# A transformer layer with spline weights: plain fp32 projections, spline products from 32-row groups, and a new order

## The diff under test

The projections (queries and keys, values, output) multiply plain fp32 operands, unsplit. The taps are multiplied in plain fp32 from the 32 rows of their matrix where they lie (gate, up and the two halves of down each have 32 of the 128 rows), two chunks in one step, into two PSUM banks; the splitting and stacking of taps is gone, and so are the splits of projection weights, of the transposed normalised rows and of the heads. The gate uses Silu on ScalarE in place of a tanh on ScalarE and a product on VectorE. The warming products ahead of the first step become 9 "heat" steps of three products at places along the list; "pace" steps are waits alone. The host arranges weights by partition and joins points and powers. The transfers of points 0 and rows are issued first, then x in halves.

```diff
 ORDER = { "sync": """
-        x.0.0 wqk.0.0 points.0.0 ident.0.0 x.1.0 wqk.0.1 rows.0.0 mask.0.0 over.0.0 points.0.1 stack.0.0 wv.0.0
-        qk_rows.0.0 wo.0.0 over.0.1 qk_rows.0.1 stack.0.1 qk_rows.1.0 turned.0.0 maxima.0.0 over_down.0.1 qk_rows.1.1
+        points.0.0 rows.0.0 x.0.0 x.0.1 x.1.0 x.1.1 ident.0.0 wqk.0.0 over.0.0 wqk.0.1 mask.0.0 points.0.1 qk_rows.0.0
+        qk_rows.0.1 over.0.1 qk_rows.1.0 wv.0.0 maxima.0.0 over_down.0.1 over_down.0.0 qk_rows.1.1 maxima.0.1
...
     "vector": """
-        stats1.0.0 raw_low.0.0 taps.0.0 norm1.0.0 stats1.1.0 turn1.0.0 raw_low.0.1 norm1.1.0 fill.0.0 qk.0.0 turn1.1.0
+        taps.0.0 fill.0.0 stats1.0.0 norm1.0.0 stats1.1.0 norm1.1.0 qk.0.0 pieces_low.0.0 qk.0.1 taps.0.1 qk.1.0
...
     "tensor": """
-        warm.0.0 warm.0.1 warm.0.2 warm.0.3 turn1.0.0 qk.0.0 turn1.1.0 qk.0.1 jumps.0.0 pieces.0.0 qk.1.0 qk.1.1
-        scores1.0.0 jumps.0.1 scores1.0.1 pieces.0.1 scores1.0.2 scores1.0.3 v.0.0 scores1.0.4 scores1.0.5 maxima.0.0
+        pace.0.0 jumps.0.0 pieces.0.0 turn1.0.0 heat.0.2 qk.0.0 qk.0.1 turn1.1.0 qk.1.0 scores1.0.0 qk.1.1 scores1.0.1
+        scores1.0.2 jumps.0.1 scores1.0.3 pieces.0.1 scores1.0.4 scores1.0.5 maxima.0.0 scores1.0.6 heat.0.4 heat.0.3
...
-        def points_of(u):
+        def points_of(u, part):
             m, c, w = chunk(u)
-            return min(u // 2, 3), TAP3[:, m, c:c + w]
+            rows, k = slice(32 * m, 32 * m + 32), (2 * (u // 2) if u < GATE_UP else 0) + part
+            return ROWS[rows, k * 128:(k + 1) * 128], TAPS[rows, 0, c:c + w]
...
-                    nc.scalar.activation(GU[:, n % 2, :], bank(what, t, n), ACT.Tanh, scale=0.5).then_inc(tanh_done, 1)
+                    nc.scalar.activation(GU[:, n % 2, :], bank(what, t, n), ACT.Silu).then_inc(silu_done, 1)
...
-                elif what == "gate":
-                    gu = GU[:, n % 2, :]
-                    dve.wait_ge(tanh_done, nth("gate", t, n))
-                    stt(out=gu, in0=gu, scalar=1.0, in1=bank(what, t, n), op0=ALU.add, op1=ALU.mult).then_inc(ga_done, 1)
...
+            def plain_rows(b, act, w):
+                for j in range(2):
+                    for k in range(KB):
+                        i = mm(b[:, j * D:(j + 1) * D], act[:, k, j * 128:(j + 1) * 128], w[:, k, :],
+                               start=j == 0 and k == 0, stop=False, skip_group_check=True)
+                return i
...
-                if what == "warm":
-                    if n == 0:
-                        pe.wait_ge(heat_filled, 1)
+                if what in ("warm", "heat"):
+                    pe.wait_ge(heat_filled, 1)
                     until_empty((what, t, n))
-                    for i in range(6):
+                    for i in range(6 if what == "warm" else 3):
                         mm(bk[:, 0:S], HEAT[:, 0:128], HEAT[:], start=True, stop=True)
-                elif what in ("jumps", "pieces"):
-                    kind, taps = points_of(n)
...
-                    pe.wait_ge(stacked[0 if n < 2 else 1], 3 * DMA)
...
-                    i = mm(bk[:, 0:chunk(n)[2]], ROWR[:, kind, part, :], taps, start=True, stop=True)
+                elif what == "pace":
+                    pe.wait_ge(*((x_loaded[0][0], DMA), (x_loaded[0][1], DMA), (mean_done[0], 1), (rstd_done[0], 1))[n])
+                elif what in TWINS:
+                    part = TWINS.index(what)
+                    pe.wait_ge(tapped, 1 if n < 1 else 2)
+                    pe.wait_ge(rows_loaded, 2 * DMA)
+                    until_empty((what, t, n))
+                    for u in (2 * n, 2 * n + 1):
+                        i = mm(chunk_bank(what, u), *points_of(u, part), start=True, stop=True)
                     i.then_inc((wj_made, ws_made)[part], 1)
...
                 elif what == "qk":
-                    pe.wait_ge(zt_low, nth("turn1", t, 0))
-                    pe.wait_ge(raw_low[n], 1)
+                    pe.wait_ge(zt_done, nth("turn1", t, 0))
+                    pe.wait_ge(wqk_loaded[n], DMA)
                     until_empty((what, t, n))
-                    columns(bk, (2 * n * 128, 2 * n * 128 + 128), WQKh, WQKl, ZT[t], qk_made)
+                    for j in range(2):
+                        for k in range(KB):
+                            i = mm(bk[:, j * S:(j + 1) * S], WQK[:, n, k, j * 128:(j + 1) * 128], ZT[t][:, k, :],
+                                   start=j == 0 and k == 0, stop=False, skip_group_check=True)
+                    i.then_inc(qk_made, 1)
...
                 elif what == "wo":
-                    pe.wait_ge(on_low[t][1], 1)
-                    pe.wait_ge(on_low[t][0], 1)
-                    pe.wait_ge(raw_low[3], 1)
+                    pe.wait_ge(ot_turned, nth("heads", t, 1))
+                    pe.wait_ge(wo_loaded, DMA)
```

More of the change, by code:

```diff
@@ L204, in spline_tables @@
     p = PLACE
[L205 to L212, removed]
+    rows = np.zeros((4, 32, 3, 2, 128))
+    rows[:2] = moments
+    rows[2:, :, 0, 0] = jump_at(p, 0).T
+    rows[2:, :, 0, 1] = piece(p, 0).T
+    powers = np.zeros((4, 8, POWERS, INTER))
     for j in range(POWERS):
-        powers[:, j] = PSI_OF ** j
+        powers[:, :, j] = (PSI_OF ** j)[:, None]
     over_down = np.maximum(PSI[None, DOWN.reshape(-1)] + p[:, None] * STEP, 0.0) ** 2
@@ L217, in spline_tables @@
     return [np.ascontiguousarray(t, dtype=np.float32) for t in (
-        rows, powers.reshape(128, INTER), over, over_down, turned.reshape(128, -1))]
-PARTS = {"turn1": 1, "qk": 2, "v": 1, "scores1": 8, "maxima": 2, "scores2": 8, "select": 8, "av": NG, "heads": 2, "heads_high": 2,
+        rows.reshape(128, -1), powers.reshape(128, INTER), over, over_down, turned.reshape(128, -1))]
+PARTS = {"heat": 60, "pace": 4, "turn1": 1, "qk": 2, "v": 1, "scores1": 8, "maxima": 2, "scores2": 8, "select": 8, "av": NG, "heads": 2, "heads_high": 2,
@@ L223 @@
          "wo": 1, "turn2": 1, "moments": 2, "gate": 4, "up": 4, "inner_high": 4, "down": 4, "y": 2, "stats1": 1, "norm1": 1, "stats2": 1, "norm2": 1,
[L224 removed]
+         "taps": 2, "jumps": 5, "pieces": 5}
 ORDER = {
     "sync": """
[L241 to L242 removed]
@@ L245 @@
     "gpsimd": """
[L246 to L250, removed]
@@ L251 @@
-    "scalar": """
[L252 to L260, removed]
@@ L261 @@
-    "vector": """
-        stats1.0.0 raw_low.0.0 taps.0.0 norm1.0.0 stats1.1.0 turn1.0.0 raw_low.0.1 norm1.1.0 fill.0.0 qk.0.0 turn1.1.0
[L263 to L270, removed]
@@ L271 @@
-    "tensor": """
-        warm.0.0 warm.0.1 warm.0.2 warm.0.3 turn1.0.0 qk.0.0 turn1.1.0 qk.0.1 jumps.0.0 pieces.0.0 qk.1.0 qk.1.1
-        scores1.0.0 jumps.0.1 scores1.0.1 pieces.0.1 scores1.0.2 scores1.0.3 v.0.0 scores1.0.4 scores1.0.5 maxima.0.0
[L274 to L281, removed]
+        fill.0.0 fill.0.1 stats1.0.0 stats1.1.0 fill.1.0 pieces.0.0 pieces.0.1 fill.1.1 pieces.0.2 pieces.0.3
@@ new lines @@
+        pieces_low.0.1 select.0.0 select.0.1 select.0.2 pieces_low.0.2 pieces_low.0.3 pieces.0.6 pieces.0.7 select.0.3
+        pieces_low.0.4 pieces_low.0.5 select.0.4 select.0.5 select.0.6 select.0.7 select.1.0 select.1.1 select.1.2
+        select.1.3 down_low.0.0 stats2.0.0 select.1.4 select.1.5 select.1.6 select.1.7 stats2.1.0 inner_low.0.1
+        down_low.0.1 down_low.0.2 down_low.0.3 inner_low.0.2 inner_low.0.3 inner_low.1.0 inner_low.1.1 inner_low.1.2""",
+    "scalar": """
+        spline_out.0.0 turn1.0.0 qk.0.0 spline_out.0.1 pieces.0.0 turn1.1.0 qk.0.1 qk.1.0 pieces.0.1 qk.1.1
+        spline_out.0.2 spline_out.0.3 maxima.0.0 pieces.0.2 scores2.0.0 pieces.0.3 scores2.0.1 v.0.0 scores2.0.2
+        maxima.0.1 pieces.0.4 scores2.0.3 spline_out.0.6 spline_out.0.7 scores2.0.4 maxima.1.0 pieces.0.5 v.1.0
+        scores2.0.5 scores2.0.6 scores2.0.7 scores2.1.0 turned_high.0.0 scores2.1.1 maxima.1.1 down_high.0.0
+        scores2.1.2 scores2.1.3 scores2.1.4 scores2.1.5 scores2.1.6 turn2.0.0 scores2.1.7 moments.0.0 gate.0.0
+        down_high.0.1 moments.0.1 down_high.0.2 gate.0.1 inner_high.0.0 inner_high.0.1 turn2.1.0 gate.0.2 gate.0.3
+        moments.1.0 inner_high.0.2 down_high.0.3 inner_high.0.3 moments.1.1 gate.1.0 inner_high.1.0 gate.1.1
+        inner_high.1.1 gate.1.2 gate.1.3 inner_high.1.2 inner_high.1.3""",
@@ new lines @@
+    "vector": """
+        taps.0.0 fill.0.0 stats1.0.0 norm1.0.0 stats1.1.0 norm1.1.0 qk.0.0 pieces_low.0.0 qk.0.1 taps.0.1 qk.1.0
+        scores1.0.0 scores1.0.1 qk.1.1 scores1.0.2 scores1.0.3 scores1.0.4 scores1.0.5 scores1.0.6 pieces.0.4
+        pieces.0.5 scores1.0.7 scores1.1.0 av.0.0 scores1.1.1 scores1.1.2 scores1.1.3 scores1.1.4 scores1.1.5
+        pieces.0.8 pieces.0.9 scores1.1.6 scores1.1.7 av.0.1 av.0.2 heads.0.0 av.0.3 heads.0.1 wo.0.0 stats2.0.0
+        norm2.0.0 av.1.0 turn2.0.0 av.1.1 heads.1.0 av.1.2 moments.0.0 av.1.3 heads.1.1 up.0.0 moments.0.1 wo.1.0
+        stats2.1.0 up.0.1 norm2.1.0 inner_low.0.0 turn2.1.0 up.0.2 up.0.3 moments.1.0 moments.1.1 up.1.0 up.1.1 up.1.2
+        up.1.3 y.0.0 inner_low.1.3 y.0.1 y.1.0 y.1.1""",
```

(128 more changed lines are left out.)

127 lines of the change are left out of this document (48 added, 79 removed).

## The computation

```python
# x: (16, 256, 256) fp32; wq, wk, wv, wo: (256, 256); 16 heads of 16; WINDOW = 32
def attn(x):
    q, k, v = ((x @ w.T).reshape(b, s, 16, 16) for w in (wq, wk, wv))
    scores = einsum('bihd,bjhd->bhij', q, k) * 16 ** -0.5
    scores = where(j - i > WINDOW // 2, -inf, scores)
    return einsum('bhij,bjhd->bihd', softmax(scores), v).reshape(b, s, 256) @ wo.T

def ffn(h):   # each weight is a Catmull-Rom spline through 2033 control points
    gate_w, up_w = spline(gate_cp, 1024, 256), spline(up_cp, 1024, 256)
    down_w = spline(down_cp, 256, 1024)
    return (silu(h @ gate_w.T) * (h @ up_w.T)) @ down_w.T

x = x + attn(layernorm(x))
x = x + ffn(layernorm(x))
```

## Where the time went without the edit

| | before |
|---|---|
| median of 3 timed runs | 107.51 us (107.28 to 108.42) |
| profiled execution, span of its slowest core | 105.3 us (no other time of it is kept) |
| spans of the eight cores | 100.3 to 105.3 us |
| TensorE busy | 86.8 us (82%) |
| VectorE busy | 70.4 us (67%) |
| GpSimd busy | 50.9 us (48%) |
| ScalarE busy | 48.7 us (46%) |
| chain that ended last | PE 37%, DMA 27%, DVE 22% |

### Profiler output for the unedited kernel

One profiled execution on the slowest core, in us unless ns is written; L12 is line 12 of the kernel. 1 busy time (PEld: TensorE's weight loads), 2 busy tenths in 40 slices (PEclk: granted clock), 3 DMA queues, 4 the chain that ended last, 5 costly groups with the idle time before them and its releaser, 6 DMA issues.

```text
span 105.3 us, 1963 instructions; the slowest of 8 cores (100.3 to 105.3 us)
## 1 busy us (share of the span) xinstructions
PE 86.8 (82%) x700; PEld 70.3 (67%) x700; DVE 70.4 (67%) x140; ACT 48.7 (46%) x85; POOL 50.9 (48%) x71
## 2 busy tenths in 40 slices
PE   5912499599934999999989998999981999999990
PEld 3702299596813866755555885579970899999990
DVE  1334898349970656174997787989789945979611
ACT  4021453583531248752763578563771417553200
POOL 7782640069560775780659856480489004150400
PEclk9995555999995555557999999999999769999999
DMA  1979999999999991004000124004000000000112
GB/s 36 222 166 256 248 256 223 318 307 271 186 177 310 356 352 64 5 6 100 0 6 6 53 53 100 6 0 100 0 0 0 0 6 0 0 0 0 56 66 83
DMA packets 8745, 11.56 MB, mean 110 GB/s; under 512 B 800, under 2 KB 6976, under 8 KB 8736
## 3 DMA queue, kind: packets, MB, share of 16 engines
q1 hardware_dynamic: 8736, 11.44, 42.1%
HBM read 5.11 MB, written 0.52 MB: 54 GB/s over the span
## 4 chain that ended last, share of the span: by engine, by line
PE 37%; DMA 27%; DVE 22%; SPq 5%; ACT 3%; issue 2%; POOL 1%
DMA TAP<-THL 10%; DMA P<-wv 8%; DMA PO<-powers 6%; PE banks L875 5%; DVE M L805 5%; PE banks L902 5%; PE banks L877 4%; PE banks L876 4%; PE banks L932 4%; DMA PO<-W 3%; DVE Z L794 3%; PE banks L936 3%; SPq L552 3%; PE banks L952 2%; DVE Z L817 2%
## 5 line engine op out<-in xcount | busy, mean ns | idle before, releaser
L805 DVE TENSOR_REDUCE M<-banks 128x2 f32<-128x288 f32 (+1 forms) x32 | 16.4, 566 | 11.9 <-PE banks L936 11.7
L621 POOL TENSOR_SCALAR_AFFINE_SELECT P<-P 128x224 f32<-128x224 f32 (+1 forms) x32 | 12.0, 401 | 10.1 <-ACT P L703 10.1
L703 ACT ACTIVATE P<-banks 128x800 f32<-128x800 f32 x16 | 13.0, 833 | 7.2 <-PE banks L952 7.2
L902 PE MATMUL banks<-TAP,ROWR 96*128 96x384 f32 (+2 forms) x20 | 9.0, 525 | 4.2 <-DMA TAP<-THL 4.2
L509 POOL TENSOR_TENSOR IN<-GU,IN 128x512 fp32r<-128x512 f32 x4 | 5.5, 1374 | 13.5 <-ACT IN L643 13.5
L636 POOL TENSOR_TENSOR W<-W,PO 128x384 f32<-128x384 f32 x4 | 4.3, 1065 | 12.1 <-ACT W L643 12.1
L875 PE MATMUL banks<-WD,IN 128*128 128x256 f32 x32 | 9.5, 296 | 0.2 <-DVE IN L509 0.2
L857 PE MATMUL banks<-ID,Z 128*128 128x128 f32 x16 | 3.9, 364 | 6.9 <-DVE Z L794 6.9
L877 PE MATMUL banks<-WD,IN 128*128 128x256 f32 x32 | 9.4, 294 | 0.0
L876 PE MATMUL banks<-WD,IN 128*128 128x256 f32 x32 | 9.4, 293 | 0.0
L932 PE MATMUL banks<-QKS 63*128 63x256 f32 (+1 forms) x64 | 8.7, 355 | 0.8 <-DVE M L805 0.7
(11 more groups left out here) (96 smaller groups left out, 238.0 us busy)
## 6 DMA issues: line engine op xcount, KB each, us to landing
QKS<-QK SPq DMA_DIRECT2D x12, 256.0 KB, 5.5
OVERD<-over_down SPq DMA_DIRECT2D x2, 512.0 KB, 6.2
PO<-W SPq DMA_DIRECT2D x8, 128.0 KB, 3.5
TAP<-THL SPq DMA_DIRECT2D x3, 320.0 KB, 8.5
TAP<-THL SPq DMA_DIRECT2D x3, 192.0 KB, 7.0
X<-x SPq DMA_DIRECT2D x2, 256.0 KB, 5.4
P<-wqk SPq DMA_DIRECT2D x2, 256.0 KB, 6.6
out<-X SPq DMA_DIRECT2D x4, 128.0 KB, 1.7
```

The lines of the kernel that those rows point to most:

```text
L621: i = nc.gpsimd.affine_select(seen, seen, [[0, 2], [1, 128 - first]], ALU.is_ge, 0.0, base=first, channel_multiplier=-1)
L703: nc.scalar.activation(P[:, g % 2, 2 * (n % 2):2 * (n % 2) + 2, :], pair(what, t, n)[:, :, 0:SW], ACT.Exp, scale=SCALE).then_inc(exp_done, 1)
L805: i = nc.vector.tensor_reduce(out=M[:, t, n // HP, it, :, n % HP], in_=pair(what, t, n)[:, :, cols], axis=AX.X, op=ALU.max, negate=True)
L902: i = mm(bk[:, 0:chunk(n)[2]], ROWR[:, kind, part, :], taps, start=True, stop=True)
```

## Timing with the edit

Run time went down by 6.0%.

| | before | after |
|---|---|---|
| median of five timed runs | 107.51 us (107.28 to 109.86) | 102.83 us (100.55 to 103.05) |
| ratio, 95% interval | | 0.940 (0.931 to 0.949) |
| profiled execution, its time and the span of its slowest core | span 105.3 us | 100.55 us, span 98.8 us |
| spans of the eight cores | 100.3 to 105.3 us | 97.4 to 98.8 us |
| mean granted clock of the cores | 0.853 to 0.916 | 0.997 to 1.000 |

The ratio times 107.51 us gives 101.0 us. Some executions of every program are disturbed and run longer, at a lower clock on one die: the ratio and the times of the experiments leave them out, the medians in this table do not, and of the kernel before this leaves one run on the first chip of the experiments (106.63 us, where all seven have a median of 109.14 us) and none on the second (107.88 us there is the median of all seven).

The account below looks back on a forecast made before the run. Early transfer waits, then TensorE and VectorE sharing the limit; savings of 3.4, 1.3, 2.5, 2.8 and 0.9 us against 3.4 us added (half of 6.8) take 7.5 us off 107.5: 100.0 us, between 94.5 and 105.5.

Parts of the forecast that it names:

- TensorE's idle time under the copies: Early, while the copies stacking the spline taps land, TensorE idles; removing the copies saves 3.4 us.
- Query and key copies freed: Query and key copies no longer queue behind the stacked tap copies; estimated saving 1.3 us.
- The low clock: Ten microseconds behind the stacked copies, TensorE at half clock; half of that cost goes, saving 2.5 us.
- slow case: 32-row pairs run in series: spline products 6.9 us more, heating 2.9 us unhidden; near 109.5 us; slower had chance 0.10.
- VectorE's relief from the gate product: From 74 to 84 us VectorE is the fuller engine; dropping its gate product saves TensorE's idle time, 2.8 us.
- The copy and subtraction of the heads: The head copy (0.43 us) and a like subtraction go, saving 0.9 us.
- Plain fp32 projections: Three passes become four in 32 places, adding 3.4 us of TensorE work before half the total addition is hidden.
- Spline products: 20 products over 8192 columns: one pass takes 3.4 us, four passes side by side in pairs 6.8 us.

## Afterwards

### Why the prediction was right, and the step in it that failed

The kernel became faster by 6.0% (ratio 0.940, interval 0.931 to 0.949), which is 101.0 us by the ratio, where 100.0 us was predicted (94.5 to 105.5). The direction, the range and the copies' wait as a saving were right; how the low clock goes away was wrong, and the gate and the spline products were mis-sized.

The main cause: the change removes the stacked copies, which TensorE waited for (4.2 us in all, 3.1 us at a stretch), and it keeps TensorE's clock at full speed on all eight cores behind that. Taking the copies alone out of the kernel before (with the low parts of the taps left out) brought 3.9 us (102.69 against 106.63 us on one chip). Taking only the eight heat steps, short products on idle data, out of the changed kernel cost at least 4.5 us (108.1 us, against 103.57 us on the same chip for the changed kernel with even a slower gate): its clock falls to half speed for 10 to 17 us on every core. Neither alone gives the result.

Point by point:

- TensorE's idle time under the copies, minus 3.4 us. Right: from 24 to 34 us it works 9.40 us where it worked 6.60 (1.15 us of it are heat products), and no wait for a transfer over 0.3 us is left behind the start.
- Query and key copies freed, minus 1.3 us. Right in size: the first score product starts at 21.13 us, before at 22.99 us.
- The low clock, minus 2.5 us as a by-product of the copies' going, with the heat steps as nothing but a cost. This step failed. With the copies gone and nothing else changed, the clock still fell among the score products, for 6.8 to 20.5 us by core (6.8 to 17.1 us before), and the slowest core of that execution took 102.7 us where the fastest took 96.1 us. With the heat gone from the changed kernel it fell too, and the stretch from the first spline product to the first output product took 55.9 us in place of 50.0 (medians of the cores). It is the heat, at the places that it has in the changed kernel's order, that holds the clock at 1.00. The prediction had named the heat only in its slow case, as 2.9 us of work with nothing hidden. The low stretch of before was also longer than the ten microseconds that were priced: the window of its slowest core from 33 to 49 us (its length, then busy time of PE, PEld, DVE, ACT and POOL, the granted clock, share and GB/s of the transfers) has a clock of 0.51:

```profile
33.00:49.00 16.00, 16.00 (x95) 10.75 (x97) 7.39 (x16) 8.19 (x15) 9.45 (x14) 0.51 0.47 164
```

- VectorE's relief from the gate product, minus 2.8 us. Too large: with that product put back, the stage from the first product behind the second normalisation to TensorE's last one takes 31.4 us where the changed kernel takes 30.3, on every core. TensorE is busy 9.51 of the 10 us from 74 to 84 us now, and all the time from 84 to 94 us, so what VectorE frees runs into TensorE.
- The copy and subtraction of the heads, minus 0.9 us. Right: from the end of the last head transpose to the first product behind it there were 0.96 us (60.08 to 61.04 us), now 0.04 us (58.27 to 58.31 us).
- Plain fp32 projections, plus 3.4 us before half of the sum is hidden. Right: a step takes 1.97 us, where its twelve split products took about 1.5 us before (26.56 to 28.05 us), some 0.45 us in each of eight steps.
- Spline products, 6.8 us if pairs from 32-row groups run side by side. They do, though the attention products from which this was taken lie on 32 columns and not on 32 rows: the two products of a pair start 0.01 us apart, and in a row of two pairs of 512 columns the next instructions follow after 0.43 us, the time of two passes (each product is two instructions of two passes). The size was short all the same. A step alone takes some 0.2 us more than its passes, for its start and end: 0.87 us for a pair of 384 columns and 1.06 to 1.13 us for 512, where 0.64 and 0.85 us were reckoned, and 1.28 and 1.71 us would be one after the other. With the first pairs at low speed (2.93 us for two) the group is busy 10.1 us. The slow case of the prediction, pairs in series, didn't come (its two terms, 6.9 and 2.9 us on 100.0, make 109.8 us rather than 109.5). The Trainium skill, TensorE: Matmul & The Clock Gate, Part 3, has products at different 32-row strips of the array run concurrently, with a measured gain of 3.07 for four of them; the trace agrees in kind, with 1.5 to 1.6 for two by the length of whole steps.

That terms of opposite sign partly made up for each other (too much for the gate, too little for the clock and for the splines) is why the sum lies within about 1 us of the 101.0 us measured; that closeness is in part luck, and no proof of each term. A kernel with the old order, no copies (nor low parts of the taps) and nine heat steps among its scores took 109.07 us, while the two of its cores whose clock held throughout took 96.5 and 96.6 us, against 97.3 to 99.0 us for the changed kernel: the full plain products, Silu and the new order together cost time at an even clock. Which of the changed kernel's places for heat matter, how much of the holding is the new order's, and why heat held the clock on some cores of that kernel and not on others, no run parted.

### What to carry to other kernels

Where a kernel is timed by its slowest core, look at the granted clock of every core before pricing work: here one program's cores differed by 10 us, nearly all of it by clock. Price a wait of TensorE and the slow stretch behind it apart: taking the copies away ended a wait of 3.1 us and left the clock low for 6.8 to 20.5 us by core. A run of waits of half a microsecond among short products can cost as much as a long wait, and filling them with products on idle data can be worth more than the products cost. It is no recipe: in another order, nine such fillers held the clock among the scores on three cores of eight. Time them without and with, and look at all cores.

### What the runs showed of the hardware that was not expected

The clock fell without any long wait: in the changed kernel without heat, after three waits of 0.54, 0.19 and 0.60 us within three microseconds; from then on four products of 256 and 144 columns took 0.70 us in place of 0.45. (On half of its cores, this one among them, it had already fallen once, for 3.4 us, at a wait of 1.3 us; the others had that wait too, without a fall.)

One execution of one program, the kernel before without copies and with nine heat steps, held the clock at 1.00 among the scores on three cores (spans 96.5, 96.6 and 98.5 us) and lost it on five (101.4 to 107.0 us). Two of its cores with the same waits of TensorE from 20 to 34 us, the longest 0.69 us, ended on either side.

The record and the products disagree at the start of the changed kernel: the granted clock is given as 1.00 from 8 to 16 us, yet the first sixteen projection instructions took 5.66 us (0.35 us each) and a later eight 1.79 us (0.22 us each), and two pairs of 384-column spline products took 2.93 us where one later took 0.87. The first nine projection instructions start 0.43 us apart, those from 16.4 us on 0.22 us. By this TensorE ran at half speed up to 16.4 us, having been idle for its first 7.8 us. The Trainium skill, TensorE: Matmul & The Clock Gate, Part 1, has the throttled state as the default that activity releases, and warns that the recorded clock events have been unreliable; these durations agree with both.
